# Shifted position scores put into the attention's score bank by TensorE's identity product instead of ScalarE's copy

**Trace summary.** How to read it: one execution, slowest core, us unless ns; L and a number is a source line. 1 busy time by engine, 2 the same in 40 slices (tenths; PEclk the granted TensorE clock), 3 DMA queues, 4 the chain that set the end, 5 groups by cost and what they waited for, 6 DMA issues and landing times. The chain is left out here.

```text
span 656.3 us, 24934 instructions
## 1 busy us (share of the span) xinstructions
PE 557.9 (85%) x10766; PEld 490.6 (75%) x10766; DVE 487.6 (74%) x1411; ACT 399.6 (61%) x693; POOL 40.3 (6%) x51
## 2 busy tenths in 40 slices
PE   2786858459999999999999896889999998765996
PEld 2564524349999999999999675879888878753586
DVE  2455978678989888888887996576667765975466
ACT  3263775368888888888888412566777761751531
POOL 0000000130100000000001000121011010041000
PEclk9999859569999999999999996799999997985999
DMA  9900500301111111111111300100000000002000
GB/s 230 307 1 35 148 17 2 97 4 50 38 45 46 46 47 46 46 46 46 46 46 39 107 2 6 58 3 2 4 3 4 2 3 1 1 0 74 0 17 23
DMA packets 37150, 28.58 MB, mean 44 GB/s; under 512 B 3727, under 2 KB 34112, under 8 KB 37088
## 3 DMA queue, kind: packets, MB, share of 16 engines
q1 hardware_dynamic: 33366, 25.61, 13.2%
q10 hardware_dynamic: 3722, 2.10, 1.3%
HBM read 16.01 MB, written 1.96 MB: 27 GB/s over the span
## 5 line engine op out<-in xcount | busy, mean ns | idle before, releaser
L1205 PE MATMUL moe_ps<-moe_xm,expert_halves 128*128 128x74 f16 x3072 | 120.4, 200 | 8.0 <-DVE moe_xm L1362 7.9
L1205 PEld LDWEIGHTS moe_ps<-moe_xm,expert_halves 128*128 128x128 f16 x3072 | 113.5, 99 | 9.1 <-DVE moe_xm L1362 7.1
L1292 ACT ACTIVATE moe_gates<-moe_ps,expert_scale 128x1184 f32<-128x1184 f32 x64 | 79.8, 1247 | 17.4 <-PE moe_ps L1219 16.5
L1213 PE MATMUL moe_ps<-moe_state,expert_halves 128*128 128x74 f16 x1984 | 76.9, 196 | 0.0
L1004 ACT COPY moe_ps<-expert_bias 128x1184 f32<-128x1184 f32 x64 | 73.4, 1148 | 2.1
L1213 PEld LDWEIGHTS moe_ps<-moe_state,expert_halves 128*128 128x128 f16 x1984 | 70.9, 97 | 0.0
L1371 DVE SCALAR_TENSOR_TENSOR moe_terms<-moe_gates 128x592 f32<-128x592 f32 x64 | 49.5, 774 | 6.8 <-ACT moe_gates L1292 2.1
L1219 PE MATMUL moe_ps<-moe_state,expert_halves 128*128 128x74 f16 x992 | 43.7, 196 | 0.0
L1380 DVE SCALAR_TENSOR_TENSOR moe_hf<-moe_gates 128x296 f32<-128x296 f32 x64 | 29.9, 467 | 16.7 <-ACT moe_gates L1300 16.7
L1680 PEld LDWEIGHTS thr_ps<-thr_h_hi,expert_halves 128*128 128x128 f16 x864 | 27.9, 96 | 15.3 <-DVE thr_h_hi L1947 15.3
L1680 PE MATMUL thr_ps<-thr_h_hi,expert_halves 128*128 128x32 f16 x864 | 32.9, 177 | 6.2 <-DVE thr_h_hi L1947 6.2
(11 more groups left out here) (388 smaller groups left out, 1295.3 us busy)
## 6 DMA issues: line engine op xcount, KB each, us to landing
hs<-moe_state SPq DMA_DIRECT2D x32, 148.0 KB, 2.2
moe_later<-moe_state SPq DMA_DIRECT2D x32, 148.0 KB, 2.2
front_region<-in_x_dram SPq DMA_DIRECT2D x6, 576.0 KB, 11.1
gates_f<-in_L_ffn_Wi_dram SPq DMA_DIRECT2D x1, 2048.0 KB, 19.4
gates_f<-in_L_ffn_Wh_dram SPq DMA_DIRECT2D x1, 2048.0 KB, 21.3
rel_pos_scores<-front_second SPq DMA_DIRECT2D x2, 528.0 KB, 3.6
front_second<-rel_pos_scores SPq DMA_DIRECT2D x8, 128.0 KB, 2.6
ffn_w<-in_L_ffn_w_dram ACTq DMA_DIRECT2D x2, 512.0 KB
```

What stands on the lines that cost most here:

```text
L1205: last = nc.tensor.matmul(dst, wgt[0][:, ex, q, :], rhs[k], start=False, stop=False, skip_group_check=True)
L1213: nc.tensor.matmul(dst, wgt[1][:, ex, q, :], state[:, 1 - s, 0, ex, :], start=False, stop=False, skip_group_check=True)
L1292: nc.scalar.activation(gates[:, g, :, 0:G, :].rearrange("p e q n -> p e (q n)"), ps[:, g * EG:(g + 1) * EG, 0:G * N], ACT.Tanh, scale=scal ...
```

**Old kernel.**

| quantity | value |
|---|---|
| median of three runs | 660.25 us |
| profiled execution, its own time | 658.05 us |
| its span in the trace | 656.3 us |
| TensorE matmul busy, whole span | 557.9 us (85%) |
| VectorE busy | 487.6 us (74%) |
| ScalarE busy | 399.6 us (61%) |
| mean granted TensorE clock | 0.924 of full speed |
| loop over the ten tiles in the trace | 84.4 to 116.6 us |
| ScalarE copy of `bds` into the bank | ten times, 614 ns each (median) |

**Task.**

```python
wn = _layer_norm(w, ln_gamma, ln_beta)
q_h, k_h, v_h = jnp.split(jnp.einsum('ibd,ed->ibe', wn, Wqkv), 3, axis=-1)   # then split in heads
AC = jnp.einsum('ibnd,jbnd->ijbn', q_h + r_w_bias, k_h)
BD = _rel_shift(jnp.einsum('ibnd,jnd->ijbn', q_h + r_r_bias, r_k))
attn_score = (AC + BD) * scale
attn_prob = jax.nn.softmax(attn_score, axis=1)
attn_vec = jnp.einsum('ijbn,jbnd->ibnd', attn_prob, v_h)
attn_out = jnp.einsum('ibe,de->ibd', attn_vec, Wo)
return w + attn_out
```

**Modification.** ScalarE's `prime` and the two opening identity products go. In each iteration TensorE instead waits until VectorE has read the bank (tile t-2), then multiplies the identity with `bds` of tile t, read through a view that reorders (key, head) to (head, key), with start=True; the four q.k products accumulate on it as before. The semaphores `primed` and `bias` go.

```diff
-            def prime(t):
-                if t >= 2:
-                    act.wait_ge(S["sub"], t - 1)
-                n = 0 if t < 4 else 1 if t < 8 else 2
-                act.wait_ge(s_in[n], 64)
-                nc.scalar.copy(ps[:, t % 2, 0:HJ].rearrange("p (n j) -> p n j", n=HEADS), bds[:, t, :].rearrange("p (j n) -> p n j", n=HEADS)).then_inc(S["bias"], 1)
-
-            act.wait_ge(S["primed"], 1)
-            prime(0)
-            prime(1)
...
-                if t + 2 < TILES:
-                    prime(t + 2)
...
-            for b in range(2):
-                last = nc.tensor.matmul(ps[:, b, 0:HJ], ident[:], rexp[:].rearrange("p j n -> p (j n)"), start=True, stop=False, skip_group_check=True)
-            last.then_inc(S["primed"], 1)
...
             for t in range(TILES + 4):
                 if t < TILES:
-                    pe.wait_ge(S["bias"], t + 1)
+                    if t >= 2:
+                        pe.wait_ge(S["sub"], t - 1)
+                    pe.wait_ge(s_in[0 if t < 4 else 1 if t < 8 else 2], 64)
+                    nc.tensor.matmul(ps[:, t % 2, 0:HJ].rearrange("p (n j) -> p n j", n=HEADS), ident[:], bds[:, t, :].rearrange("p (j n) -> p n j", n=HEADS),
+                                     start=True, stop=False, skip_group_check=True)
                     for b in range(4):
```

More of the change, by code:

```diff
@@ L328, in front_stage @@
                  "sel", "v", "var", "std", "var2", "std2", "h", "wn", "off2", "resid", "wnt_tp", "wnt", "q", "qr", "qw", "bd", "bd_sb", "bd_zero", "bd_out", "k", "kx", "kx_a",
-                 "v_mm", "vx", "vx_a", "ind", "primed", "bias", "ac", "sub", "mx", "e", "pt", "pt_sb", "pv", "den", "av", "avt", "avt_sb", "wo", "ao",
+                 "v_mm", "vx", "vx_a", "ind", "ac", "sub", "mx", "e", "pt", "pt_sb", "pv", "den", "av", "avt", "avt_sb", "wo", "ao",
                  "ew", "ewo", "asum", "asum_all", "allmax", "scale", "scale_o", "whi", "whi_v", "wlo", "wohi", "brow", "btp", "bcol")
```

**Forecast.** The prediction took TensorE to bound the attention loop: 5.5 us for eight products, less 0.8 (stall), 1.2 (clock) and 1.5 us (end slack), gives +2.0 us, passed on by the barrier. Forecast 662.2 us, range 660.6 to 664.3 us.

**Effect.** New time over old: 1.0060, so slower.

The changed kernel takes 665.08 us (median of 11 runs, 661.03 to 668.75) against 660.51 us for the kernel before in the same comparison (11 runs, 658.13 to 663.50). The ratio is 1.0060, with a 95% interval from 1.0034 to 1.0086, which on 660.5 us is 4.0 us (2.2 to 5.7); the medians themselves lie 4.6 us apart. The profiled execution took 663.21 us, with a span of 661.4 us against 656.3 us.

The account below looks back on a forecast made before the run.

Parts of the forecast that it names:

- TensorE bounds the loop, ScalarE has room: Attention loop: TensorE busy 4.90 to 4.99 of 5.00 us, ScalarE 1.5 to 2.4 us spare, its 0.61 us copy mostly hidden.
- The price of one product at full clock: New identity product on TensorE: 1.04 us at half clock, estimated at half that, 0.52 us, at full clock.
- Eight of ten products on the path: Tiles 0 and 1 cost nothing while VectorE is busy elsewhere; the other eight products cost 5.5 us.
- What comes back: Savings in the attention loop set against the products' price: 0.8, 1.2 and 1.5 us.
- the stall behind ScalarE's weight scaling: Middle of the loop: TensorE stalled about 1.1 us there, of which some 0.8 us should vanish.
- a clock that rises 2 to 3 us earlier: TensorE's unbroken work from 91.3 us on lifts its clock, at half until 99 us, sooner; worth about 1.2 us.
- slack near the end: VectorE's 1.27 us weight split holds the last maximum about 1.2 us; with the tile before, slack takes 1.5 us.
- the loop's sum: Attention loop: 5.5 us of products less 0.8, 1.2 and 1.5 us gives +2.0 us.
- The loop is not the whole: End of the attention stage: it closes in a barrier, so the loop's +2.0 us reaches the kernel's end.
- The other side: Early tiles: clock up by about 94 us, 2.3 instead of 2.8 us each, 0.5 us left, 660.7 us; within 0.2%: 0.27.

**Why the prediction was right in direction and wrong in size.**

The forecast was 662.2 us, slower than the kernel before by 2.0 us, with a range of 660.6 to 664.3 us. Measured: 665.08 us against 660.51 us, a ratio of 1.0060 (1.0034 to 1.0086), outside the range. The direction was right, but the sum came near only because two kinds of errors partly cancelled: one product was priced at half of what it holds at full clock, and what comes back was taken too small.

**Main cause.** TensorE is the tight engine of the attention loop, and the change puts on it, for each of ten tiles, a float32 identity product that reads its moving operand with 32 bytes from value to value. That product holds TensorE's queue for 1.01 us at full clock, so tiles start 2.73 us apart instead of 1.82 us and the loop, from its first maximum to the barrier, grew from 27.0 to 29.7 us. With the same change but the product reading the position scores in stored order it held the queue for 0.53 us and the loop took 27.0 us; with the values read in stored order and put in their places by a scattered write it took 27.0 us too; with no product at all it took 24.4 us.

**TensorE bounds the loop, ScalarE has room: right.** It was read from busy times of 4.90 to 4.99 us in windows of 5 us, and afterwards TensorE is busy 5.00 of 5.00 us.

**The price of one product at full clock: the step that failed.** The prediction took the two opening identity products of the kernel before (1.04 us each at half clock), which read their operand in order, and halved that to 0.52 us for full clock, 5.5 us for eight products. For an operand in order the price is right (0.53 us measured). But the new product strides, and its duration no longer follows the clock: 1.01 us between starts at full clock, 1.04 us at half clock (91.57 to 92.61 us in the changed trace). Tiles came 0.91 us further apart by it (2.73 - 1.82 us), so the eight products cost about 7.3 us by this estimate instead of 5.5 us. The Trainium skill, in "Advanced Engine Details and Errata", SBUF Cachelines, says that SBUF has 16-byte lines and that accesses which each fall in another line are penalised; the trace agrees, as 32 bytes of stride make each record 639 ns instead of 382 ns. The same page of the Trainium skill, in PSUM Cachelines, says that any non-contiguous pattern in PSUM slows matrix products significantly; here the measurement differs and decides, since the product that writes with 128 bytes between neighbours took 382 ns, the same as the one that writes in order.

**Eight of ten products on the path: right.** The prediction counted the products of the first two tiles as free. They ran while VectorE was still at the weights and ended before the first maximum.

**What comes back: too small, the clock above all.** The prediction gave 0.8 us for the stall behind ScalarE's weight scaling, 1.2 us for a clock that rises 2 to 3 us earlier, and 1.5 us of slack near the end, 3.5 us together. By the same estimate 7.3 - 2.7 = 4.6 us came back. From the first maximum to the scores of tile 5 the changed kernel took 11.3 us (89.7 to 101.05) and the kernel before 10.0 us (89.9 to 99.93), 1.3 us more for four products that by the estimate cost 3.6 us: 2.3 us came back there. The clock was full at about 94.5 us instead of 99.5 us, some 5 us earlier, which is the likely main part of it; what ScalarE's copies cost in these tiles is in it too and was not separated. In the ten profiled executions the clock was full 7.6 to 9.6 us after the first maximum in the four kernels with ScalarE's copies, and 4.8 to 6.2 us after it in the six without. The stall gave 1.2 us (a distance of 3.01 us where 1.82 us is the rule), but not because the copies went: with the copies gone and no product it was still 2.68 us, and only with the product there too was it no longer than its neighbours. The end gave 1.1 us: the distance to the last tile had been 1.98 us, and from its scores to the barrier the changed kernel took 7.4 us instead of 8.3 us.

**Luck in the loop's sum.** It was forecast at +2.0 us and measured at +2.7 us, close for a price that was half of the true one. With the product that reads in order, which costs at full clock just what the prediction said, the loop was 27.0 us, as long as in the kernel before (26.2 to 27.0 us with its variants), and not 2.0 us longer. So the forecast of a slower loop rested on terms that were off both ways; only the strided read made it come true.

**The loop is not the whole.** It explains 2.7 us, or up to 3.5 us if the loop of 26.2 to 26.4 us of two later variants of the kernel before is taken. The comparison says 4.0 us (2.2 to 5.7), which includes both, and a pair of kernels with and without the change, both with GpSimd's subtraction ahead of VectorE's cast behind the attention, differs by 5.8 us (3.3 to 8.3), of which their loops give 3.5 us, just inside the interval. Between the profiled executions of the two kernels themselves, 5.1 us apart, the rest lies in two places that the change does not touch: 1.2 us in the preparation of the LSTM experts, where GpSimd and VectorE meet in an order that depends on tenths of a microsecond, and 1.4 us behind the LSTM steps, where TensorE's clock fell to half. Both also appear in the kernel before with one wait added to GpSimd (preparation 23.8 us, as in the changed kernel, and 7.9 us behind the LSTM steps instead of 5.5). A plain delay of 2.8 us at the end of the attention, put into the kernel before with GpSimd's subtraction first, cost 3.3 us (1.2 to 5.4), so nothing shows that what follows multiplies a later barrier. Whether the changed kernel meets the slow forms of these places more often, and why, stays open: kernels with the product but a loop of 27.0 us were still 2 to 3 us slower than their partners without it (1.0043, 1.0015 to 1.0070, with the read in stored order; 1.0030, 1.0002 to 1.0058, with the scattered write; 3.1 us, 0.9 to 5.3, in the pair with the fixed order), and their traces do not settle it. With the read in stored order the preparation took 24.4 us, but it took 24.5 us in the kernel with no product too, which was no slower than the kernel before (0.9973, 0.9941 to 1.0005); with the scattered write it was the stretch behind the LSTM steps (7.1 us instead of 5.5); in the pair with the fixed order no stretch shows a loss. The mean granted clock does not settle it either: it was 0.925 over the changed kernel's 11 executions and 0.921 over 31 of the kernel before, and the earlier rise in the loop is part of that difference.

**The other side.** A clock at full by 94 us was named as the way to 660.7 us. The clock did come at about 94.5 us, and the kernel was slower all the same, because the strided product does not run faster with the clock. Read in order, it left the loop at 27.0 us, near the 0.5 us more that this way out had said of it.

**What to carry to other kernels.**

Before a copy is moved to TensorE as an identity product, ask which engine is tight in that stretch, and look at how the moving operand is read: a price taken from a product that reads in order does not hold for one that strides, and halving it for full clock least of all. If a reordering has to be made by such a product, put it on the bank's side, where 128 bytes between neighbours cost nothing here; the strided read cost 2.7 us of loop over ten tiles. Even so the change did not pay here: with the scattered write the kernel was at 1.0030 (1.0002 to 1.0058) of the kernel before. An effect of 0.5% of a long kernel should be read from its own stretch of the trace, since stretches that no edit touched moved by 1 to 4 us from one profiled execution to the next (the first maximum of this loop stood between 89.7 and 93.5 us).

**What the runs showed of the hardware that was not expected.**

- A product of 256 float32 columns took 639 ns a record with the operand read at 32 bytes of stride, and 382 ns with it in order; at half and at full clock the strided one held the queue about equally long (1.04 and 1.01 us). A scattered write of the bank made no difference (382 ns).
- A small instruction of VectorE can be held for the whole of a GpSimd instruction: the cast of 128x20 values took 3.10 us beside GpSimd's 3.03 us subtraction and 0.18 us without it, and a subtraction of 128x10 values took 3.03 us in the kernel with the scattered write:

```profile
130.41 3.03 POOL L1060 TENSOR_TENSOR moe_x_lo<-moe_xt,moe_x_hi 128x1184 f16<-128x1184 f32 x1 [9.17 <-issue]
130.45 3.03 DVE L1114 TENSOR_TENSOR moe_e<-moe_top 128x10 f32<-128x10 f32 x1
```

  The Trainium skill, in "SBUF — State Buffer", SBUF: two separate sides, calls the port pair that the two engines share an exclusive lock, which a GpSimd operation, or a VectorE operation that uses two ports or, against a GpSimd operation that reads SBUF, has two inputs in SBUF, keeps for the whole instruction if it starts first. By that rule the trace agrees for the subtraction, which GpSimd's preceded by 0.04 us (130.41 and 130.45 us); for the cast the starts do not decide it, since its record begins 0.03 us ahead of GpSimd's (129.30 and 129.33 us) and it was held all the same.
- One added wait that lets GpSimd go first made the kernel before 0.5% faster (0.9949, 0.9925 to 0.9974) while the changed one went from 1.0060 to 1.0037 of the kernel before, which is within the noise. In the five profiled executions in which the order was left free, GpSimd's subtraction began 12.4 to 13.5 us behind the barrier, and the preparation took 22.6 to 24.5 us, the longer the later it began.
